# Audio keys and values made ahead in the delta stage and kept in DRAM, with the cross-attention step written in another order

## The chip, the cores and the metric

The kernel runs on one core of one Trainium2 chip. The metric is the device time of one execution in microseconds (us), from one profiled execution and from timed runs. A core has five engines that run their own instruction streams and wait for each other on semaphores: TensorE (PE in the profile; PEld are its weight loads), VectorE (DVE), ScalarE (ACT), GpSimd (POOL) and SyncE (SP), which here issues every DMA.

## The reference

Six blocks run one after the other on x of 16 x 256 x 128 floats, each followed by a layer norm of x plus the block's result: a state-space scan, a self-attention, an expert layer, a delta rule ("delta"), a cross-attention ("cross") and a second expert layer. The two blocks of this change are:

```
# delta rule, 8 heads of 16 channels seen as planes: vector work, token after token
k, q, v = short_conv(x @ Wk.T + bk), ...      # then norms, a recurrence over blocks, an average
o = o2b_weighted_delta_rule(k, q, v, b); o = o * rsqrt(mean(o*o) + 1e-6) * rms_w; return o @ Wout.T + bout

# cross-attention, 16 heads of 64; context is ctx_1024 (16 x 1601 x 128), not x
ctx_t, ctx_i, ctx_a = context[:, :77], context[:, 77:93], context[:, 93:]     # 1508 audio rows
sim = q @ (ctx_t @ Wk) + relative part; out  = softmax(sim) @ v + relative part
out = out + stream(Wk_ip, Wv_ip, ctx_i) * (tanh(alpha) + 1)
out = out + stream(Wk_ap, Wv_ap, ctx_a) * (tanh(beta) + 1)                    # the audio stream
return out @ Wo + bo
```

The audio keys and values (ctx_a times two 128 x 1024 matrices) depend on the inputs alone, not on x.

## The kernel before

**Delta stage** (`delta_stage`). Six blocks of code stand one behind the other, each with a barrier of all engines at its end: `project_and_convolve` (TensorE), `normalise`, `solve_blocks`, `recurrence` (VectorE), `average` (VectorE scans and multiplies, GpSimd makes inputs and adds outputs), `project_out` (TensorE). From `normalise` to `average` TensorE has nothing to do.

**Cross stage** (`cross_stage`). A loop over 16 batches, and in it 8 steps, one for each pair of heads p. A step overlaps two pairs. For the *next* pair, TensorE makes audio scores, transposed, in six groups of two key tiles (`scores`, L2196; 12 tiles of 128 keys). ScalarE copies each group to SBUF (`keep_scores`, L2367, "keep 0 to 5"), and VectorE keeps a running maximum (`peak`, L2546), then the maximum `best` (L2549). TensorE turns `best` (`turn_max`, L2206), VectorE reduces it to one negative maximum for each query (`negmax`, L2553), TensorE spreads that again over partitions (`spread_max`, L2216). For the *current* pair, VectorE adds that maximum to the scores (`shift`, L2563: two pieces for each of two heads, 8 and 4 tiles), ScalarE takes the exponentials (L2375), TensorE multiplies with the values (`attend`, L2232, piece 0 and 1), and GpSimd adds the exponentials up (L2477, L2481). The denominators of the pair before are inverted on ScalarE (L2380, L2382).

Between these stand "fills": small TensorE products that go through two PSUM banks (`fill`) in turn, so that a fill waits until the one two places before has been emptied. The lists are written out by hand: three fills of audio values ("v", L2068), three of audio keys ("k", L2059) in every step, three turned context tiles ("ct", L2087) a batch, and the text and image work in `SMALL`, by step: queries "tq", text keys "kt", text scores "s", text values "vc", turned probabilities "c", text outputs "cp", the output projection "out", the turned rows "xt". `by_dve` says which fills VectorE empties; ScalarE empties the others. Each engine goes through its list strictly in order; semaphores join them.

```
            if lead:
                turn_max(nq)
                make(b, *keys[2])
                spread_max(nq)
            if main:
                attend(b, p, 1)
```

## Time and profile before

| | |
|---|---|
| three timed runs | 7190.99, 7204.62, 7209.19 us (median 7204.62) |
| the profiled execution: its own time, its span | 7200.04 us, 7198.3 us |
| delta stage's vector blocks (`normalise` to `average`) | about 1827 to 2595 us |
| cross stage, first and last `best` of its 128 pairs | 2739.9 and 6523.1 us |
| busy in the whole span: PE, DVE, ACT, POOL | 73%, 59%, 45%, 37% |
| mean granted TensorE clock | 0.878 |

A row of a timeline gives a start, a length, the engine, the line, what it writes and reads, and in brackets how long the engine had been idle and what released it. Matmul records of float32 come in two for each matmul of the program. The granted clock is a share of 2.4 GHz: TensorE stands at 0.5 or at 1.0 of it, and a stretch between shows a mix. What the execution spends outside of its span is 1.7 us.

### The profile page before, as it was taken

The page shows a single profiled execution, that of the slowest core. Times are in us where ns is not written, and L with a number is a line of the kernel's source. Part 1 is how long each engine was busy: PE and PEld are TensorE (multiplying, and loading weights), DVE is VectorE, ACT ScalarE, POOL GpSimd, SP SyncE. Part 2 cuts the span into 40 slices and gives each one's busy share as a digit, 9 for nine tenths or more (in the row PEclk, how much of TensorE's full clock was granted, in tenths as well). Part 3 has the DMA queues.
Part 4 walks back from the last instruction along what each step waited for, and adds up shares of the span by engine and source line. Part 5 has one row for each costly group of instructions (what it writes and reads, how often), then busy time and mean ns, then how long its engine had stood idle before and what let it go on. Part 6 is the DMA issues. An engine that isn't in the chain of part 4 may idle for free. (4 is left out here: it accounts for less than half of the span.)

```text
span 7198.3 us, 99810 instructions
## 1 busy us (share of the span) xinstructions
PE 5256.0 (73%) x32914; PEld 3589.3 (50%) x32914; DVE 4268.1 (59%) x5019; ACT 3254.6 (45%) x5357; POOL 2697.5 (37%) x1959
## 2 busy tenths in 40 slices
PE   6777799958100037888888888888888888885898
PEld 3444688847100034555555555555555555554576
DVE  7888544434898955556555655565556555654212
ACT  4555444411000005555555555555555555552334
POOL 4444100000002824555555555555555555553000
PEclk8888899979555568999999999999999999996899
DMA  0000000020000011000000000000000000000000
GB/s 16 7 8 8 19 9 11 8 76 30 0 0 2 0 43 40 25 11 23 17 25 11 22 18 25 11 20 20 25 11 20 20 25 11 20 15 18 12 9 15
DMA packets 255912, 127.00 MB, mean 18 GB/s; under 512 B 143610, under 2 KB 248530, under 8 KB 253266
## 3 DMA queue, kind: packets, MB, share of 16 engines
q1 hardware_dynamic: 255569, 122.27, 6.2%
q8 instruction: 235, 3.85, 0.2%
q14 instruction: 108, 0.88, 0.0%
HBM read 71.52 MB, written 50.72 MB: 17 GB/s over the span
## 5 line engine op out<-in xcount | busy, mean ns | idle before, releaser
L2477 POOL TENSOR_TENSOR cross_part<-cross_part,cross_sT 128x512 f32<-128x512 f32 (+2 forms) x1280 | 1345.9, 1056 | 150.2 <-ACT cross_sT L2375 69.9
L2196 PE MATMUL cross_ps_s<-cross_qT,cross_kT 64*128 64x256 f32 x6144 | 888.2, 417 | 328.0 <-ACT cross_sT L2367 213.5
L2367 ACT ACTIVATE cross_sT<-cross_ps_s 128x1024 f32<-128x1024 f32 x768 | 781.7, 1018 | 589.4 <-PE cross_ps_s L2196 589.4
L2563 DVE TENSOR_TENSOR cross_sT<-cross_sT,cross_ps_m 128x2048 f32<-128x2048 f32 (+1 forms) x512 | 884.3, 1748 | 135.2 <-PE cross_ps_m L2216 135.2
L2546 DVE TENSOR_TENSOR cross_run<-cross_run,cross_ps_s 128x1024 f32<-128x1024 f32 x512 | 623.7, 1218 | 539.8 <-ACT cross_sT L2367 537.4
L2196 PEld LDWEIGHTS cross_ps_s<-cross_qT,cross_kT 64*128 64x128 f32 x6144 | 571.1, 195 | 643.9 <-DVE cross_run L2546 372.1
L2477 POOL TENSOR_TENSOR cross_part<-cross_sT 128x512 f32<-128x512 f32 x256 | 325.7, 1272 | 1474.9 <-ACT cross_sT L2375 1457.3
L2375 ACT ACTIVATE cross_sT<-cross_sT 128x2048 f32<-128x2048 f32 (+1 forms) x512 | 758.8, 1482 | 163.5 <-DVE cross_sT L2563 146.6
L2232 PE MATMUL cross_ps_u<-cross_sT,cross_v 128*64 128x256 f32 (+1 forms) x6144 | 765.9, 401 | 5.4 <-DVE cross_oT L2568 5.4
L1696 PE MATMUL dout_ps<-dout_w,delta_o 128*128 x512 | 63.3, 288 | 792.4 <-DMA dout_w<-in_delta_out_dram 782.8
L2232 PEld LDWEIGHTS cross_ps_u<-cross_sT,cross_v 128*64 128x64 f32 (+1 forms) x6144 | 439.5, 144 | 338.1 <-issue 164.9
L2059 PE MATMUL cross_fill<-cross_ctxT,cross_w_ka 128*128 128x512 f32 x768 | 469.3, 700 | 13.1 <-ACT cross_sti L2349 12.4
L361 POOL TENSOR_TENSOR scan_hc<-scan_h,scan_c_sb 128x1024 f32<-128x1024 f32 x128 | 301.9, 2358 | 441.2 <-DVE scan_h L698 441.2
L1696 PEld LDWEIGHTS dout_ps<-dout_w,delta_o 128*128 128x128 f32 x512 | 61.8, 203 | 794.1 <-issue 794.1
L2068 PE MATMUL cross_fill<-cross_w_va,cross_ctxT 128*128 128x128 f32 x3072 | 447.7, 289 | 0.0
L2068 PEld LDWEIGHTS cross_fill<-cross_w_va,cross_ctxT 128*128 128x128 f32 x3072 | 374.6, 192 | 130.1 <-issue 90.3
L2546 DVE TENSOR_TENSOR cross_run<-cross_sT,cross_ps_s 128x1024 f32<-128x1024 f32 x128 | 156.3, 1221 | 364.7 <-ACT cross_sT L2367 364.7
L1587 POOL TENSOR_TENSOR davg_a<-delta_u,delta_planes 128x4096 f32<-128x4096 f32 x8 | 120.7, 15089 | 635.2 <-DVE delta_u L1622 635.2
L2349 ACT ACTIVATE cross_kT<-cross_fill 128x512 f32<-128x512 f32 x384 | 227.7, 593 | 232.1 <-PE cross_fill L2059 232.1
L698 DVE TENSOR_TENSOR_SCAN scan_h<-scan_ps_d,scan_drive 128x512 f32<-128x512 f32 x256 | 298.5, 1207 | 7.8 <-DVE scan_drive L686 2.6
L3024 DVE SCALAR_TENSOR_TENSOR moe_x<-experts_ps_y,moe_prob,moe_x 128x128 f32 x256 | 72.3, 344 | 385.3 <-PE experts_ps_y L2967 385.1
L1006 ACT ACTIVATE self_prob<-self_ring,self_negmax 128x256 f32<-128x256 f32 (+1 forms) x512 | 209.2, 426 | 196.4 <-DVE self_negmax L1058 195.6
(362 smaller groups left out, 9943.8 us busy)
## 6 DMA issues: line engine op xcount, KB each, us to landing
skew_rel_dram<-cross_skew SPq DMA_DIRECT2D x16, 1632.0 KB, 5.5
cross_cs<-in_ctx_dram SPq DMA_DIRECT2D x16, 704.0 KB
cross_skew<-skew_rel_dram SPq DMA_DIRECT2D x16, 616.0 KB, 4.7
skew_prob_dram<-cross_pcat SPq DMA_DIRECT2D x16, 616.0 KB, 5.5
ffn_w<-in_ffn_w_dram SPq DMA_DIRECT2D x32, 256.0 KB, 2.9
experts_w<-in_moe_w_dram SPq DMA_DIRECT2D x16, 256.0 KB, 3.0
dproj_wpad<-in_delta_w_dram SPq DMA_DIRECT2D x1, 3000.0 KB, 10.2
cross_pcat<-skew_prob_dram SPq DMA_DIRECT2D x16, 152.0 KB, 3.9
```

The lines of the kernel that those rows point to most:

```text
L361: nc.gpsimd.tensor_tensor(hc[:, g % 4, :, :, :], h[:, q, :, :, :], bc(c_sb[:, q, :, :], 2, HALF), ALU.mult)\
L698: nc.vector.tensor_tensor_scan(h[:, q, i, :, :].rearrange("p m t -> p (m t)"), ps_d[i][:, :, :].rearrange("p m t -> p (m t)"), drive[:, q, ...
L2059: nc.tensor.matmul(bank[:, :], w["ka"][:, p * P:(p + 1) * P], ctxT[:, i * SPAN:(i + 1) * SPAN], start=True, stop=True).then_inc(fill_ps, 1)
L2068: mm = nc.tensor.matmul(bank[:, t * P:(t + 1) * P], ctxT[:, at:at + P], w["va"][:, p * P:(p + 1) * P], start=True, stop=True)
L2196: mm = nc.tensor.matmul(ps_s[g % 2][:, o, i, :], kT[p % 2][rows, kt * P:(kt + 1) * P], qT[rows, p, :], start=True, stop=True)
L2232: mm = nc.tensor.matmul(ps_u[rows, 0, :], v[p % 2][0:m, kt, rows], sT[p % 2][0:m, o, kt, :], start=(kt == 0), stop=(kt == AT - 1), skip_gr ...
L2349: return nc.scalar.activation(dst, src, ACT.Copy)
L2367: nc.scalar.activation(sT[p % 2][:, :, SG_T * g:SG_T * g + SG_T, :], ps_s[g % 2][:, :, :, :], ACT.Copy)\
L2375: nc.scalar.activation(tiles, tiles, ACT.Exp).then_inc(exps, 1)
L2477: nc.gpsimd.tensor_tensor(dst, left, right, ALU.add).then_inc(parted, 1)
L2546: nc.vector.tensor_tensor(run[:, :, :, :], best_yet, ps_s[g % 2][:, :, :, :], ALU.max).then_inc(peaked, 1)
L2563: nc.vector.tensor_tensor(tiles, tiles, bc(ps_m[:, o, :], 1, hi - lo), ALU.add).then_inc(shifted, 1)
```

## The change

The audio keys and values of all batches and pairs are made in the delta stage, in one block that replaces `normalise`, `solve_blocks`, `recurrence` and `average` (`solve_and_average`). VectorE's and GpSimd's instructions there stay the same in kind, number and order; `u` and `o` take the places of `v` and `kb`, and the scratch tiles share one arena. Beside them TensorE makes 816 fills (a batch: 3 of turned context, 24 of keys, 24 of values, each filling one of 8 PSUM banks), ScalarE copies each to a store slot, and SP stores them to the new DRAM tensors `keys` and `values`: a key fill is one store of 256 KB (3 slots), four value fills are one of 1 MB (2 slots), 201 MB in all. ScalarE puts the last steps of the average behind the values of batch 13. In the cross stage the fills "k", "v" and "ct" are gone, and SP loads keys and values of a pair, 768 KB each, into the same double buffers. The step is written in another order, the turned maximum becomes a fill ("mx"), the text work is spread over all eight steps in an early and a late list, the two halves of the exponentials' sum go to TensorE unadded (GpSimd's last add, L2481, goes).

```diff
-        with ExitStack() as inner:
-            normalise(nc, Scope(nc, inner, "dnorm"), inner, const, k, q, v, kb, eta)
...
-            average(nc, T, const, Scope(nc, inner, "davg"), inner, k, q, u, o)
+            solve_and_average(nc, T, const, Scope(nc, inner, "dkv"), k, q, v, kb[:, :, :], eta)
...
+    fills = [("ct", 0, i) for i in range(3)]
+    for b in range(B):
+        fills += [("k", b, p, i) for p in range(HP) for i in range(3)]
+        if b + 1 < B:
+            fills += [("ct", b + 1, i) for i in range(3)]
+        fills += [("v", b, h, t) for h in range(2) for t in range(AT)]
...
+    @block.sync
...
+            if f[0] == "k":
+                sp.wait_ge(kv_sb, n + 1)
+                sp.dma_start(T["keys"][b, p, :, 512 * i:512 * i + 512], kst[slot][:, :]).then_inc(keys_out[slot], 16)
+            if f[0] == "v" and f[3] % 4 == 3:
+                sp.wait_ge(kv_sb, n + 1)
+                sp.dma_start(T["values"][b, 4 * h:4 * h + 4, :, (t - 3) * P:(t + 1) * P].rearrange("a p n -> p a n"),
+                             vst[slot][:, :, :, :].rearrange("p a t n -> p a (t n)")).then_inc(values_out[slot], 16)
+    @block.tensor
+        for n, f in enumerate(fills):
+            wait_past(pe, kv_sb, n + 1 - KV_BANKS)
...
+    @block.scalar
+        act.wait_ge(weights_in, 48)
+        own.link(nc.scalar.activation(gains[:, :], gains[:, :], ACT.Tanh))
...
+            if f[0] == "k":
+                wait_past(act, keys_out[slot], 16 * use)
+            if f[0] == "v":
+                wait_past(act, values_out[slot], 16 * use)
+            act.wait_ge(kv_ps, n + 1)
+            nc.scalar.activation(dst, src, ACT.Copy).then_inc(kv_sb, 1)
+            if f == ("v", ROOT_BATCH, 1, AT - 1):
+                root()
...
+EARLY = {0: [("cp", 3)],
+         1: [("s", 0, 0), ("s", 0, 1)],
...
+         4: [("xt",), ("ti",)],
...
+LATE = {0: [("out", 0), ("out", 1)],
...
+        4: [("kt", 0), ("tq", 0)],
...
+        6: [("c", 0, 0), ("c", 1, 0), ("cp", 0), ("c", 0, 1), ("c", 1, 1), ("cp", 1)],
...
+            def next_keys(b, p):
+                    hold(sp, s_ps, (q + 2) * SGROUPS)
+                    load_keys(*((b, p + 3) if p + 3 < HP else (b + 1, p + 3 - HP)))
...
             def step(b, p, lead, main):      # TensorE
+                if lead:
+                    for g in range(3):
+                        scores(nb, np_, g)
+                if is_real(nq - 2):
+                    denominators(nq - 2, np_)
+                if main:
+                    make(b, *EARLY.get(p, []))
+                if lead:
+                    for g in range(3, SGROUPS):
+                        scores(nb, np_, g)
+                if main:
+                    attend(b, p, 0)
+                    make(b, *LATE.get(p, []))
+                if lead:
+                    make(b, ("mx", np_))
+                    spread_max(b, np_, nq)
+                if main:
+                    attend(b, p, 1)
```

ScalarE in the cross stage, step 5 of a batch, is shown first: what it did before (cross_sT are the scores of a pair, cross_ps_s the PSUM groups, cross_rden the denominators, cross_v and cross_kT the audio values and keys).

```order
L2367 ACTIVATE cross_sT<-cross_ps_s 128x2x512
L2375 ACTIVATE cross_sT<-cross_sT 128x2048
L2367 ACTIVATE cross_sT<-cross_ps_s 128x2x512
L2375 ACTIVATE cross_sT<-cross_sT 128x2048
L2349 ACTIVATE cross_v<-cross_fill 128x512
L2380 ACTIVATE cross_rden<-cross_ps_u 128x256
L2382 ACTIVATE cross_rden<-cross_rden 128x256
L2367 ACTIVATE cross_sT<-cross_ps_s 128x2x512
L2349 ACTIVATE cross_v<-cross_fill 128x512
L2367 ACTIVATE cross_sT<-cross_ps_s 128x2x512
L2375 ACTIVATE cross_sT<-cross_sT 128x1024
```

And the same place of ScalarE in the changed kernel, the step whole; L2388 writes queries and the last row text keys.

```order
L2449 ACTIVATE cross_sT<-cross_ps_s 128x2x512 x2
L2457 ACTIVATE cross_sT<-cross_sT 128x2048
L2449 ACTIVATE cross_sT<-cross_ps_s 128x2x512
L2457 ACTIVATE cross_sT<-cross_sT 128x2048
L2462 ACTIVATE cross_rden<-cross_ps_u 128x256
L2464 ACTIVATE cross_rden<-cross_rden 128x256
L2388 ACTIVATE cross_qT<-cross_fill 128x512 x2
L2449 ACTIVATE cross_sT<-cross_ps_s 128x2x512
L2457 ACTIVATE cross_sT<-cross_sT 128x1024
L2449 ACTIVATE cross_sT<-cross_ps_s 128x2x512 x2
L2457 ACTIVATE cross_sT<-cross_sT 128x1024
L2431 ACTIVATE cross_kti<-cross_fill 128x4x93
```

Six copies of keys and values left the step, and keep 1 moved ahead of the first exponential, keep 4 and 5 ahead of the last.

VectorE in the same step before, from the running maximum on (cross_ps_m holds the spread maximum, cross_run and cross_best the running and the last maximum):

```order
L2546 TENSOR_TENSOR cross_run<-cross_run,cross_ps_s 128x1024
L2563 TENSOR_TENSOR cross_sT<-cross_sT,cross_ps_m 128x1024
L2546 TENSOR_TENSOR cross_run<-cross_run,cross_ps_s 128x1024 x2
L2549 TENSOR_TENSOR cross_best<-cross_run 128x512
L2590 TENSOR_REDUCE cross_pcat<-cross_pcat 128x16
L2553 TENSOR_REDUCE cross_negmax<-cross_ps_m 128x4
```

The same stretch of VectorE in the changed kernel:

```order
L2617 TENSOR_TENSOR cross_run<-cross_run,cross_ps_s 128x1024 x3
L2620 TENSOR_TENSOR cross_best<-cross_run 128x512
L2629 TENSOR_TENSOR cross_sT<-cross_sT,cross_ps_m 128x1024
L2656 TENSOR_REDUCE cross_pcat<-cross_pcat 128x16
L2384 TENSOR_REDUCE cross_negmax<-cross_fill 128x4
```

The last shift of the current pair moved behind `best`; the negative maximum is now read from a fill bank.

ScalarE in the delta stage of the changed kernel, from the scaled value weights on (delta_planes are k, q and v; dkv_bank the eight PSUM banks, dkv_kst and dkv_vst the store slots); before, these instructions stood in separate blocks and no copies between them:

```order
L1610 ACTIVATE dkv_wv<-dkv_wv,dkv_gains 128x1024
L1611 ACTIVATE dkv_arena<-delta_planes 128x4096
L1612 ACTIVATE dkv_arena<-delta_planes 128x4096
L1613 ACTIVATE dkv_arena<-delta_planes 128x4096
L1614 ACTIVATE dkv_arena<-delta_eta 128x512
L1616 ACT_TABLE_LOAD
L1616 ACTIVATE dkv_arena<-dkv_arena 128x1024
L1619 ACTIVATE dkv_arena<-dkv_coef 128x4096 x2
L1643 ACTIVATE dkv_ctxT<-dkv_bank 128x512 x3
L1643 ACTIVATE dkv_kst<-dkv_bank 128x512 x24
L1643 ACTIVATE dkv_ctxT<-dkv_bank 128x512 x3
L1643 ACTIVATE dkv_vst<-dkv_bank 128x4x128 x24
```

The squares that VectorE starts from now stand behind a load and a scaling of weights, and the copies of the fills behind the two fades (L1619).

## Rows read from the trace of the kernel before

**Rows 1.** Windows: busy us (instructions) of each engine, granted clock, DMA share, GB/s.
```profile
100.00:700.00 600.00, 439.17 (x1482) 247.55 (x1482) 534.73 (x635) 307.62 (x546) 245.20 (x104) 0.87 0.03 8
...
2760.00:6500.00 3740.00, 3132.96 (x21317) 1981.81 (x21315) 2202.65 (x1998) 2191.14 (x2906) 2066.64 (x1721) 0.95 0.07 19
```

**Rows 2.** The tile cross_best: min/median/max ns, first and last start.
```profile
L2549 DVE TENSOR_TENSOR cross_best<-cross_run x128: 691/1125/1205, 2739.9 to 6523.1; 128x512 f32<-128x512 f32 x128
```

**Rows 3.** Timeline of one step of the cross stage (step 5 of a batch).
```profile
3839.31 0.68 DVE L2553 TENSOR_REDUCE cross_negmax<-cross_ps_m 128x4 f32<-128x512 f32 x1
...
3840.05 1.12 PE L2216 MATMUL cross_ps_m<-const_ident,cross_negmax 128*128 128x128 f32 x4 [3.07 <-DVE cross_negmax L2553]
...
3841.29 4.49 DVE L2563 TENSOR_TENSOR cross_sT<-cross_sT,cross_ps_m 128x2048 f32<-128x2048 f32 x2 [1.30 <-PE cross_ps_m L2216]
...
3845.20 1.02 ACT L2367 ACTIVATE cross_sT<-cross_ps_s 128x1024 f32<-128x1024 f32 x1 [7.59 <-PE cross_ps_s L2196]
...
3846.12 1.90 ACT L2375 ACTIVATE cross_sT<-cross_sT 128x2048 f32<-128x2048 f32 x1
...
3847.92 1.01 ACT L2367 ACTIVATE cross_sT<-cross_ps_s 128x1024 f32<-128x1024 f32 x1
...
3850.62 0.60 ACT L2349 ACTIVATE cross_v<-cross_fill 128x512 f32<-128x512 f32 x1
...
3851.10 0.39 ACT L2380 ACTIVATE cross_rden<-cross_ps_u 128x256 f32<-128x256 f32 x1
...
3851.84 1.01 ACT L2367 ACTIVATE cross_sT<-cross_ps_s 128x1024 f32<-128x1024 f32 x1
...
3854.26 1.13 PE L2196 MATMUL cross_ps_s<-cross_qT,cross_kT 64*128 64x256 f32 x8 [1.79 <-ACT cross_sT L2367]
...
3858.97 3.67 PE L2232 MATMUL cross_ps_u<-cross_sT,cross_v 128*64 128x256 f32 x32
...
3860.53 1.22 DVE L2546 TENSOR_TENSOR cross_run<-cross_run,cross_ps_s 128x1024 f32<-128x1024 f32 x1 [1.37 <-ACT cross_sT L2367]
3861.79 1.13 DVE L2549 TENSOR_TENSOR cross_best<-cross_run 128x512 f32<-128x512 f32 x1
...
3864.19 0.67 DVE L2553 TENSOR_REDUCE cross_negmax<-cross_ps_m 128x4 f32<-128x512 f32 x1
```

**Rows 4.** Timeline: the start of another step, which TensorE entered busy.
```profile
4051.52 0.69 DVE L2553 TENSOR_REDUCE cross_negmax<-cross_ps_m 128x4 f32<-128x512 f32 x1 [1.08 <-PE cross_ps_m L2206]
...
4055.91 1.02 ACT L2367 ACTIVATE cross_sT<-cross_ps_s 128x1024 f32<-128x1024 f32 x1 [2.93 <-PE cross_ps_s L2196]
```

**Rows 5.** Groups by line from 3000 to 6300 us (110 steps): busy us, mean ns | idle before.
```profile
L2059 PE MATMUL cross_fill<-cross_ctxT,cross_w_ka 128*128 128x512 f32 x658 | 404.6, 703 | 11.7 <-ACT cross_sti L2349 11.1
L2068 PE MATMUL cross_fill<-cross_w_va,cross_ctxT 128*128 128x128 f32 x2640 | 385.2, 289 | 0.0
...
L2582 DVE TENSOR_REDUCE cross_small<-cross_sti 128x32 f32<-128x2464 f32 x14 | 38.1, 2720 | 8.3 <-ACT cross_sti L2431 8.3
...
L2431 ACT ACTIVATE cross_sti<-cross_sti 128x2976 f32<-128x2976 f32 x14 | 37.7, 2694 | 0.0
```

**Rows 6.** Timeline of the delta stage: the vector blocks' first and last instructions.
```profile
1828.95 3.62 ACT L1445 ACTIVATE dnorm_sq<-delta_planes 128x4096 f32<-128x4096 f32 x1 [1.79 <-PEq L55]
...
2563.82 8.80 POOL L1598 TENSOR_TENSOR delta_o<-delta_o,davg_a 128x4096 f32<-128x4096 f32 x1 [13.09 <-DVE davg_a L1633]
...
2590.53 4.42 DVE L1638 TENSOR_TENSOR delta_o<-delta_o,davg_rms 128x4096 f32<-128x4096 f32 x1
```

**Rows 7.** Groups by line, delta stage: float32 products at full clock.
```profile
L1389 PE MATMUL dproj_ps<-dproj_xT,dproj_wpad 128*128 x800 | 174.9, 382 | 2.6 <-DMA dproj_taps<-in_delta_taps_dram 1.9 <-ACT dproj_raw L1404 0.8
```

**Rows 8.** DMA issues: count, KB each, median us to landing.
```profile
skew_rel_dram<-cross_skew SPq DMA_DIRECT2D x16, 1632.0 KB, 5.5
...
ffn_w<-in_ffn_w_dram SPq DMA_DIRECT2D x32, 256.0 KB, 2.9
...
x_dram<-dout_x SPq DMA_DIRECT2D x16, 128.0 KB, 1.9
```

More of the change, by code:

```diff
@@ L1576, in average, with key_slot @@
     act_own = c.sem("act_own")
-    block = c.block()
+    weights_in = c.sem("weights_in")
+    weights_ready = c.sem("weights_ready")
+    ctx_in = [c.sem(f"ctx_in{i}") for i in range(3)]
+    kv_ps = c.sem("kv_ps")
+    kv_sb = c.sem("kv_sb")
+    keys_out = [c.sem(f"keys_out{i}") for i in range(KEY_SLOTS)]
+    values_out = [c.sem(f"values_out{i}") for i in range(2)]
+    fills = context_fills()
+    at_fill = {f: n for n, f in enumerate(fills)}
+    block = c.block()
+    def key_slot(b, p, i):
+        n = (b * HP + p) * 3 + i
+        return n % KEY_SLOTS, n // KEY_SLOTS
@@ L1584, in _ @@
+        for slot in range(KEY_SLOTS):
+            sp.wait_ge(keys_out[slot], 16 * (B * HP * 3 // KEY_SLOTS))
+        for slot in range(2):
+            sp.wait_ge(values_out[slot], 16 * (B * AT // 4))
     @block.gpsimd
@@ L1620, in _ @@
         own.link(nc.vector.memset(tiny[:, :], NORM_EPS))
+        for i in range(2):
+            dve.wait_ge(squared, i + 1)
+            nc.vector.tensor_reduce(norm[:, i, :], sq[:, i, :, :].rearrange("p d n -> p n d"), AX, ALU.add).then_inc(lengths, 1)
+        dve.wait_ge(expd, 2)
+        own.link(nc.vector.tensor_scalar(ee, ee, 1.0, None, ALU.add))
+        own.link(nc.vector.reciprocal(eta[:, :], ee))
+        own.link(nc.vector.tensor_scalar(ev, ev, 1.0, None, ALU.add))
+        own.link(nc.vector.reciprocal(ev, ev))
@@ L2439, in turn @@
                 own.settle()
-            keep(-1, *[f for f in OF_NEXT if f not in step_fills(HP - 1) or f[0] == "tq"])
-            step(-1, HP - 1, True, False, [])
+            keep(-1, *OF_NEXT)
+            step(-1, HP - 1, True, False)
             cycles(act, turn)
```

579 lines of the change are left out of this document (289 added, 290 removed).

## The prediction

> **What bounds the kernel now.** I read the windows first. In the cross stage, 3740 us of the span, no engine is full: PE 84%, DVE 59%, ACT 59%, POOL 55% [rows 1]. So a chain through several engines sets the step. The tile `best` gives its length: 127 steps in 3783 us, 29.79 us each [rows 2]. Then I followed one step in the timeline [rows 3], 24.88 us from one negative maximum (3839.31) to the next (3864.19), with little text work in it. The chain is: negmax, spread, the first shift at +1.98, and ScalarE's keep 0 at +5.89, because `attend` and two score groups stand in front of it on TensorE. From there ScalarE has hardly a gap until the last keep: keeps of 0.92 us pitch, long exponentials of 1.80, two logarithm steps of 0.74, and copies of keys and values at 0.48 (3850.62 to 3851.10). Then peak 5 (+21.22), `best` (+22.48), turn, negmax. TensorE started this step after 3.07 us of idleness, and its four spreads took 1.12 us. In a step that it entered busy, keep 0 came at +4.39 [rows 4], 1.5 us sooner. I call these a cold and a warm start.
>
> In the delta stage the vector blocks take from about 1827.2 to 2595.0, 768 us [rows 6], with TensorE idle after 1828. Work put under them is free as long as it ends with them.
>
> **The cross step.** I walk the new order with the durations of [rows 3], times from negmax, cold start. Keep 0 +5.89, keep 1 +6.81, exponential +7.73, keep 2 +9.53, exponential +10.45, logarithms +12.25, keep 3 +12.99 to +14.01 (the logarithms and keep 2 stood at +11.79 and +12.53 before, but a value copy and then more copies behind each keep). Peak 3 ends +15.27, which frees the bank for scores 5 (1.13), so keep 5 is +16.5 to +17.5; ScalarE puts an exponential and keep 4 in that gap. Peak 5 to +18.8, `best` (1.05) to +19.85, the last shift (half of a long one's 2.24, so 1.2) to +21.06, negmax +21.1. The turn (0.65) lies under the last shift, and `attend` (3.67) from +16.45 ends at +20.1, just in time. So 21.1 cold and 19.6 warm, against 24.9 and 23.4: 3.8 us less in a step without text. GpSimd's twelve adds stay, its thirteenth goes, and it is not on this chain.
>
> Text work. Before, a step costs 29.79 - 24.1 (half of the starts cold) = 5.7 us above a bare one. After, I walk it item by item. Early items on ScalarE stand ahead of keep 3 and push it by their copies, about 6 us a batch. Late items stand between `attend` and the turn on TensorE, and where there are two or more, their banks are freed by ScalarE only behind its last exponential, about 1.1 us after the last shift. That delays negmax by about 2.8, 3.8, 5.0, 3.4, 8.3, 1.4, 10.4 and 3.2 us in steps 0 to 7 (sum 38). Step 4 is the one that gets worse: the last shift now precedes the last exponential, then two copies, then the text exponentials of 2.69 us, then VectorE's sums of 2.72 and about 1.5 more [rows 5]. 44 us a batch is 5.5 a step, as before within my error. So the spread over steps by itself brings nothing; the order and the missing copies do.
>
> TensorE loses key and value fills of 404.6 + 385.2 us in 110 steps, 7.2 a step [rows 5], of 29.79 x 0.84 = 25, and 17.9 of 26 us leave it near 70% busy. At 73% busy the granted clock was 0.87 in another stage, at 84% it was 0.95 here [rows 1]. I add 0.6 us a step for more cold starts and slower products: 20.35 + 5.5 + 0.6 = 26.5. Bounds: nothing (25.9), and 1.6 (27.5), every start cold and `attend` late. Gain: 127 x (29.79 - 26.5) = 418 us, bounds 291 to 494.
>
> The loads of 768 KB twice a step are issued more than a step ahead; a store of 1632 KB takes 5.5 us [rows 8], so even behind the skew transfers they land in time. SP waits in order: in step 2 the skew waits stand ahead of the next keys, and in step 5 `skew_probs` ahead of the next values. What stands behind has at least one more step of room.
>
> **The delta stage.** TensorE: 800 records of 256 columns took 174.9 us, 0.219 each, at full clock [rows 7]. A fill of 512 columns is two records of double length, 0.875 us. A batch of 48 such and 3 turned fills (0.7) is 44 us. ScalarE's copy has 0.48 pitch, half of that. The stores: no row shows 256 KB from SBUF to DRAM. It lies between 1.9 us for 128 KB out and 2.9 for 256 KB in [rows 8]; I take 2.4. A key slot goes round in copy 0.60, store 2.4, two semaphores 0.2, and three slots give 1.07 us a key fill. A value slot takes four fills and a store of 1 MB, between 2.9 and 5.5, say 4.5; two slots, filled from full banks at 0.48, go round in 6.8 us for eight fills, less than TensorE's 7.0, so 0.875. A batch: 24 x 1.07 + 24 x 0.875 + 2 = 49 us. Bounds: 44 (TensorE alone), and 60 (each store as slow as 5.5 for a megabyte and 2.9 for keys, with queueing between them).
>
> The Trainium skill, "DMA: Bandwidth & Descriptors", section "Anatomy of one DMA", puts a transfer at about 2.0 us plus its bytes over 436 GB/s. By it the key store is an estimated 2.6 us, a key fill 1.13 and the batch 51; the 1.9 us row for 128 KB agrees roughly (its fit: 2.3).
>
> The block's end is then a maximum of two chains. VectorE's: `added` last at 2572.6, +745 after the block's start; the weights' load and tanh stand ahead of ScalarE's squares, about +8, and three barriers (one shows as 1.79 us of idleness before the first square [rows 6]) and a load of coefficients of some 3 us go from the path, about -6 together: +747. The copies': they start behind the fades, at about +36, and 14 batches of 49 end at +722. So ScalarE waits for VectorE at +747, the roots take 13.5 (2572.6 to the last multiplication's start at 2590.5, less one such of 4.4 [rows 6]), and the remaining 102 fills, 8 of them waiting in banks, need 94 x 0.96 = 90 and the last store 5: +858. That is 90 us more than 768. With 44 a batch it is +850 (82 more), with 60 it is 36 + 840 + 13.5 + 113 + 5 = +1008 (240 more). The two batches behind the roots cover nothing; VectorE has 10 us of work left under them.
>
> The cross stage's start loses the wait for scaled weights and about nine fills, but has 2.3 MB more to load: -5.
>
> **Sum** against the profiled execution's own 7200.0 us: -418 + 90 - 5 = 6867. The median of the shown runs, 7204.6, stands 0.06% above it; I say 6870.
>
> **Rivals.**
> *A, fills at a slow pace (ends slower).* If stores wait in each other's way, ScalarE holds the banks, TensorE idles and falls to half clock, and each fill costs its 1.75 us. Then 816 x 1.75 + 55 = 1483, 715 more than 768, and the kernel takes 7200 - 423 + 715 = 7490. It decides from 1.4 us a fill on, where the block grows by the 423 us gained elsewhere. For it: 201 MB of stores, half of them in pieces of 256 KB, and no row of such traffic. Against it: the store row of 1632 KB in 5.5 us is 300 GB/s, and 201 MB at that rate are 670 us, inside the block.
> *B, fills at 1.1 to 1.3 us.* The block ends 170 to 330 later than before, total 6950 to 7110. For it: the same queueing, mild.
> *C, cross at its lower bound, fills at TensorE's pace.* -494 + 82 - 5: 6780; if text items hide better behind ScalarE's gaps than I walked (another 1 us a step), 6650.
> *D, TensorE cold through the cross stage.* Spread, `attend`, scores 0 and 5, the turn at half speed lengthen a step by some 4.5 us beyond my 0.6 (rows 3 against 4 show 1.5 for the start alone): the gain falls to nothing and the block's 90 stays, 7140 to 7290. The Trainium skill, "TensorE: Matmul & The Clock Gate", section "HAM oscillation", says that waits between bursts can return the array to half clock again and again. Against it: with pauses of 2 to 4 us in almost every step the stage had 0.95 [rows 1].
> *E, the change hides nothing* since keys and values were not on the chain: 7290, the block's 90 alone. Against it, ScalarE copies stand in its gapless stretch [rows 3].
>
> **How the numbers follow.** Chances: my forecast (6760 to 6950) 0.54, C 0.17, B 0.18, A 0.04, D 0.05, E 0.02. The range from 6660 to 7080 leaves out A, D, E and the ends of B and C. 0.3% is 21 us, about what a measurement of this kernel can tell from no change. Slower by more: A and most of D and E, 0.08; within it 0.02; faster 0.90.
>
> **What would show each step.** The changed profile should show `best` to `best` 26.5 us on average, steps of about 20 us without text; step 4 no shorter than 27; VectorE busy nearly as before in the delta block; its copies at 0.9 to 1.1 us pitch; ScalarE waiting for `added` before the roots; a block of about 858 us; a granted clock between 0.85 and 0.95 in the cross stage. Wrong would be: key stores landing after more than 3 us, loads of keys or values that scores wait for, or a granted clock under 0.8 in cross.

## The result and the profile after

The changed kernel takes 7029.4 us (median of four runs, 7017.5 to 7036.1) against 7202.7 us (7191.0 to 7209.2) beside it: a ratio of 0.9759, 95% interval 0.974 to 0.9778. It is faster by 173 us. 6870 was forecast, a gain of 330; direction and range held, and about half of the gain did not come.

The page of the profiled execution (7017.5 us) gives the engines' busy time and the granted clock in 40 slices:

```profile
span 7015.7 us, 95638 instructions
...
PE 5345.3 (76%) x31122; PEld 3520.1 (50%) x31122; DVE 4282.2 (61%) x5018; ACT 3278.6 (47%) x5361; POOL 2518.2 (36%) x1831
...
PEclk8888899978999968888888888888988888886999
```

Three stretches of that span, in the columns of [rows 1]: the delta block while fills are made, the time between the last fill ahead of the roots and the roots, and the cross stage:

```profile
1830.00:2466.00 636.00, 603.00 (x1523) 274.83 (x1524) 593.14 (x471) 412.34 (x724) 156.84 (x11) 0.97 0.78 296
2467.00:2588.00 121.00, 6.66 (x16) 2.66 (x14) 106.28 (x10) 8.27 (x8) 86.53 (x6) 0.54 0.04 16
...
2760.00:6300.00 3540.00, 2559.24 (x17933) 1619.65 (x17933) 2224.82 (x2026) 1788.24 (x2124) 1892.94 (x1599) 0.86 0.24 74
```

TensorE is full beside VectorE's delta work (95% of 636 us) and then has nothing for 121 us. In the cross stage it is 72% busy at a granted clock of 0.86, where it had 84% and 0.95 [rows 1].

The tile `best`, as in [rows 2]:

```profile
L2620 DVE TENSOR_TENSOR cross_best<-cross_run x128: 691/723/1239, 2809.2 to 6339.6; 128x512 f32<-128x512 f32 x128
```

These two starts divide the result. The first `best` comes 69.3 us later than before: that is the delta block and the cross stage's start. The 127 steps take 3530.4 us, 27.80 each, 252.8 less than 3783.2. Behind the last `best` 676.1 us remain, 0.9 more. Together -182.6, the difference of the two spans. Forecast were +85 and -418.

The chain inside the cross step, averaged over 14 batches (112 steps, 27.95 us on average) by subtracting each step's negative maximum from the starts and ends in the trace; the first two lines are the forecast's walk, which had no text work in it:

```
                        scores 0  keep 0  keep 3  attend 0        last shift  turn of  next negative
                        starts    starts  starts  starts / ends   ends        best     maximum
walk, cold start          -        5.89   12.99   16.45 / 20.1     21.06       -        21.1
walk, warm start          -        4.39   11.49                    19.56                19.6
measured, all steps      4.29      5.55   13.32   17.42 / 22.32    21.92      25.66     27.95
  step 0 (of a batch)    5.39      6.57   13.65   17.59 / 22.21    22.35      25.82     27.17
  step 1                 3.28      4.46   12.73   16.96 / 22.11    21.30      24.63     26.48
  step 2                 5.12      6.65   14.55   19.01 / 24.39    23.35      26.11     30.23
  step 3                 5.45      6.89   15.17   19.12 / 23.71    23.56      25.62     27.02
  step 4                 3.27      4.45   11.93   16.35 / 21.75    20.74      24.43     31.92
  step 5                 5.28      6.46   14.49   17.98 / 21.65    22.76      23.39     24.07
  step 6                 3.28      4.46   11.54   15.48 / 20.63    20.05      30.00     30.80
  step 7                 3.27      4.45   12.49   16.85 / 22.12    21.22      25.24     25.92
```

The delta block begins as before, at 1827.6, and project_out's first instruction stands at 2677.2, 849.6 later. Its timeline (ctx copies, keys, the squares of the average L1624, the first fills behind the roots, project_out):

```profile
1860.39 1.55 ACT L1643 ACTIVATE dkv_ctxT<-dkv_bank 128x512 f32<-128x512 f32 x3
...
2575.37 3.62 ACT L1624 ACTIVATE dkv_arena<-delta_kb 128x4096 f32<-128x4096 f32 x1 [106.89 <-POOL delta_kb L1576]
...
2588.66 1.55 ACT L1643 ACTIVATE dkv_kst<-dkv_bank 128x512 f32<-128x512 f32 x3
...
2589.29 15.48 PE L1597 MATMUL dkv_bank<-dkv_ctxT,dkv_wk 128*128 128x512 f32 x32 [115.63 <-ACT dkv_kst L1643]
...
2677.22 6.92 POOL L1767 MEMSET dout_w<- 128x8192 f32 x1 [101.88 <-POOLq L55]
```

ScalarE's copies of 14 batches ended at 2467, a batch in 43.3 us (the 714 copies from 1860.4 to 2466.9, by 14). Then it waited 106.9 us for the last add on GpSimd, and TensorE, its eight banks full, for ScalarE. The remaining 102 fills came behind the roots and hid under nothing, with 93 us of idleness on VectorE. The stores (DMA issues: count, KB each, median us to landing):

```profile
keys_dram<-dkv_kst SPq DMA_DIRECT2D x384, 256.0 KB, 2.0
values_dram<-dkv_vst SPq DMA_DIRECT2D x96, 1024.0 KB, 4.1
```

### The profile page after: what moved, and what is told of

The parts are those of the page before. It is cut to its first block and busy times, and to the rows that moved or that the text cites. A ratio compares the mean times of both kernels' runs of the same rounds, so it can differ in the third digit from the quotient of the medians.

```text
span 7015.7 us, 95638 instructions
## 1 busy us (share of the span) xinstructions
PE 5345.3 (76%) x31122; PEld 3520.1 (50%) x31122; DVE 4282.2 (61%) x5018; ACT 3278.6 (47%) x5361; POOL 2518.2 (36%) x1831
## 5 line engine op out<-in xcount | busy, mean ns | idle before, releaser
L2325 PE MATMUL cross_ps_u<-cross_sT,cross_v 128*64 128x256 f32 (+1 forms) x6144 | 958.8, 476 | 4.0 <-DVE cross_oT L2634 4.0
L2325 PEld LDWEIGHTS cross_ps_u<-cross_sT,cross_v 128*64 128x64 f32 (+1 forms) x6144 | 521.6, 173 | 412.9 <-issue 299.4
L1597 PE MATMUL dkv_bank<-dkv_ctxT,dkv_wk 128*128 128x512 f32 x768 | 336.3, 598 | 139.2 <-ACT dkv_kst L1643 115.6
L1565 POOL TENSOR_TENSOR dkv_arena<-delta_planes 128x4096 f32<-128x4096 f32 x8 | 121.0, 15129 | 639.7 <-DVE delta_planes L1721 639.7
L2309 PE MATMUL cross_ps_m<-const_ident,cross_negmax 128*128 128x128 f32 x512 | 105.0, 340 | 311.4 <-DVE cross_negmax L2384 311.4
L1601 PE MATMUL dkv_bank<-dkv_wv,dkv_ctxT 128*128 128x512 f32 x768 | 334.8, 594 | 4.8 <-ACT dkv_kst L1643 4.7
L1597 PEld LDWEIGHTS dkv_bank<-dkv_ctxT,dkv_wk 128*128 128x128 f32 x768 | 147.0, 192 | 325.6 <-issue 152.6
L1643 ACT ACTIVATE dkv_kst<-dkv_bank 128x512 f32<-128x512 f32 x384 | 227.9, 599 | 152.9 <-DMA keys_dram<-dkv_kst 128.4
L3058 ACT ACTIVATE experts_hT<-experts_ps_h,experts_b 128x512 f32<-128x512 f32 x256 | 173.7, 687 | 245.3 <-PE experts_ps_h L3022 245.2
L564 PE MATMUL scan_ps_y<-scan_hc,const_ident 128*128 128x512 f32 x512 | 281.9, 678 | 3.9 <-POOL scan_hc L361 3.8
```

Source lines behind the costliest of these rows:

```text
L564: mm = nc.tensor.matmul(ps_y[:, :, :], ident[:, :], hc[:, g % 4, i, :, :], start=(g == 0 and i == 0), stop=(g == GROUPS - 1 and i == SG - 1))
L1597: mm = nc.tensor.matmul(out[:, :], wk[:, p * P:(p + 1) * P], ctxT[b % 2][:, 4 * i:4 * i + 4, :].rearrange("p t n -> p (t n)"), start=True, ...
L1601: mm = nc.tensor.matmul(out[:, :], ctxT[b % 2][:, t, :], wv[:, 512 * h:512 * h + 512], start=True, stop=True)
L2325: mm = nc.tensor.matmul(ps_u[rows, 0, :], v[p % 2][0:m, kt, rows], sT[p % 2][0:m, o, kt, :], start=(kt == 0), stop=(kt == AT - 1), skip_gr ...
```

## The experiments

All start from the changed kernel. "Less" and "more" are each ratio less 0.9759, times 7202.7 us. A step that "lost" time got shorter. With intervals of 0.002 on either side, differences under some 20 us are not told from none.

### 1. The roots behind batch 15

```diff
-ROOT_BATCH = 13
+ROOT_BATCH = 15
```

> ROOT_BATCH 15 for 13: ScalarE reaches its last steps of the average behind the copies of all 16 batches, not of 14. In the changed kernel a batch of fills took 43.3 us (51 copies), so 14 batches were copied at 2467 and ScalarE then waited 106.9 us for the last add of GpSimd at 2575. Theory 1 (the fills go at TensorE's pace, the wait is real slack): the two last batches, 87 us, fit under it, they end near 2556, the wait shrinks to about 20 us, and project_out starts some 74 us sooner: 7029 - 74 = 6955. Theory 2 (the copies and stores behind the roots hide something that project_out would wait for, its loads or barriers): the gain is under 40 us, 6990 or more.

Measured: 6946.3 us, ratio 0.9642 (0.9626 to 0.9658), 84 us less. The wait for GpSimd shrank, and everything behind the roots was gone:

```profile
2575.54 3.62 ACT L1624 ACTIVATE dkv_arena<-delta_kb 128x4096 f32<-128x4096 f32 x1 [24.79 <-POOL delta_kb L1576]
```

Theory 1 stands, theory 2 falls. The project_out block begins at 2601.0 and not at 2677.2, so 76 of the 82 us by which the delta block had grown were in the choice of the batch. The first `best` comes at 2731.9 us, 8 us ahead of the kernel before, since the start of the cross stage got shorter too.

### 2. The loads of keys and values

```diff
-                sp.dma_start(kT[p % 2][:, :], T["keys"][b, p]).then_inc(k_in[p % 2], 16)
+                n = AT * P if isinstance(b, int) and b == 0 and p < 2 else P
+                sp.dma_start(kT[p % 2][:, 0:n], T["keys"][b, p, :, 0:n]).then_inc(k_in[p % 2], 16)
```

The values' load is cut in the same way, so this kernel leaves out most of the keys and values.

> The loads of keys and values in the cross stage bring 64 KB instead of 768 KB, except for the first two of each, so later pairs compute with stale keys and values; number, order and semaphores of the transfers stay. Forecast's view (the loads are issued more than a step ahead and nothing waits for them): within 15 us of 7029. Rival (the 200 MB read beside the products are part of what the cross step lost, by late landing or by slowing the transfers of the skew): faster by more than 30 us, 7000 or less.

Measured: 7022.7 us, ratio 0.9752 (0.9734 to 0.977), 5 us less, inside what cannot be told. 200 MB of loads are hidden, as forecast; the rival falls.

### 3. Products in TensorE's wait

Clock theory against order theory: what lengthened the tail of the step, from the last shift's end to the negative maximum (6.0 us, walked at 4.75)? The clock theory blames work at half clock behind TensorE's wait, the order theory what stands ahead of the negative maximum on VectorE.

```diff
+            def warm(b, p, nq, count):
...
+                bank = take_bank(b, items[0])
+                for _ in range(count):
+                    nc.tensor.matmul(bank[:, :], ident[:, :], w["q"][:, 0:SPAN], start=True, stop=True)
...
+                        if g == SGROUPS - 1:
+                            warm(b, p, nq, 3)
                         scores(nb, np_, g)
```

> Three products of 512 columns (0.875 us each at full clock) into the next fill bank, in TensorE's wait of about 3.3 us ahead of scores 5; their result is overwritten. Clock theory: the tail of a step, last shift to negative maximum, took 6.0 us where 4.75 was forecast, because TensorE comes out of that wait and does attend piece 0 partly at half clock (4.9 us on average where 3.67 is its length at full clock). Then attend 0 comes back to 3.7, the step falls by 1.2 us to about 26.6, and the kernel to 7029 - 150 = 6880. Order theory (VectorE's text work and the last exponential stand ahead of the negative maximum, whatever TensorE does): attend gets shorter but the time falls by less than 50 us. Should the three products come too late they delay scores 5 by up to 2 us and the kernel gets slower by up to 250.

Measured: 6993.4 us, ratio 0.9715 (0.9693 to 0.9736), 32 us less. The same `attend` piece 0 in step 1 of a batch; first the changed kernel, with what stood ahead of it:

```profile
3744.22 2.08 PE L2298 MATMUL cross_ps_s<-cross_qT,cross_kT 64*128 64x256 f32 x8 [3.52 <-DVE cross_run L2617]
...
3746.23 5.23 PE L2325 MATMUL cross_ps_u<-cross_sT,cross_v 128*64 128x256 f32 x32
```

And with the products:

```profile
3737.61 2.31 PE L2346 MATMUL cross_fill<-cross_w_q,const_ident 128*128 128x512 f32 x5
...
3739.85 1.13 PE L2298 MATMUL cross_ps_s<-cross_qT,cross_kT 64*128 64x256 f32 x8
...
3740.91 3.67 PE L2325 MATMUL cross_ps_u<-cross_sT,cross_v 128*64 128x256 f32 x32
```

Out of 3.5 us of idleness the eight products of scores 5 take 2.08 us and not 1.13, half clock (1.2 GHz), and `attend` is at half clock for its first part: 5.23 for 3.67. With work ahead of them both are at full length. So the first half of the clock theory is shown, and `attend` ended 1.0 us sooner on average (21.31). The second half is not: only 0.28 us a step came back (27.52 from `best` to `best`). Steps 1 to 4 and 7 lost 0.6, 1.2, 1.6, 2.3 and 1.9 us, but step 0 grew by 3.5, step 5 by 0.9 and step 6 by 1.5. In step 6 TensorE then waits 3.6 us for VectorE's far sums, and its text products run at half clock (1.82 us for eight, 1.06 before): the cold stretch had moved. In step 0, at the turn of the loop over batches, TensorE stands still with nothing that releases it, here in the middle of scores 0:

```profile
3698.64 0.70 PE L2298 MATMUL cross_ps_s<-cross_qT,cross_kT 64*128 64x256 f32 x4 [2.47 <-issue]
3702.53 4.64 PE L2298 MATMUL cross_ps_s<-cross_qT,cross_kT 64*128 64x256 f32 x20 [3.19 <-issue]
```

The changed kernel has the first of these two stalls (2.0 to 2.55 us in 13 of 14 batches) and not the second. The kernel before has the first too, 2.1 to 2.6 us in 13 of 14 batches, so the change did not bring it:

```profile
3692.44 1.09 PE L2196 MATMUL cross_ps_s<-cross_qT,cross_kT 64*128 64x256 f32 x6 [2.31 <-issue]
```

What it is was not tried.

### 4. The products in five steps only

```diff
-                        if g == SGROUPS - 1:
+                        if g == SGROUPS - 1 and p in (1, 2, 3, 4, 7):
                             warm(b, p, nq, 3)
```

> The three products of 512 columns ahead of scores 5 stand only in steps 1, 2, 3, 4 and 7. With them in all steps attend piece 0 took 3.67 us everywhere (4.9 before), those five steps got 0.6, 1.2, 1.6, 2.3 and 1.9 us shorter, 7.6 together, but step 0 grew by 3.5 (TensorE stood 3.2 us longer at the loop's turn, in the middle of scores 0, with nothing that released it), step 5 by 0.9 and step 6 by 1.5. Clock theory: without the three bad places 7 us a batch remain, 110 us: 6920. If the gains of those steps are only time that the next places take back: 6990 as with all eight.

Measured: 7008.3 us, ratio 0.9737 (0.9717 to 0.9756), 16 us less, which is not told from none. The five steps lost 5.3 us a batch together, and step 0 (+2.0) and step 5 (+3.3, its `attend` now 5.66 us where it had been 3.67) took it back. The second stall of experiment 3 is gone and the gain did not come all the same. The forecast of 110 us falls: in this kernel time won on TensorE in one place was taken back in another.

### 5. The last shift between the last two peaks

```diff
                 ahead(4)
+                lower(1, 1)
                 ahead(5)
-                lower(1, 1)
```

> VectorE's last shift stands between the last two peaks instead of behind best; VectorE was idle there for 1.26 us on average, and the shift takes 1.21. ScalarE's order is unchanged. Theory of the released banks (a late fill waits until ScalarE, behind its last exponential, has emptied the one two places ahead; that exponential starts at +21.95 because the last shift is the last work of VectorE): the exponential starts at about +18.8, the late fills wait less, steps 0, 1, 6 and 7 get 1 us or more shorter, 5 to 8 us a batch, 80 to 130 us in all, 6900 to 6950. Clock theory and the theory of VectorE's text work: TensorE gets to the turn no sooner, since attend and the late products stand ahead of it, so within 30 us of 7029.

Measured: 6969.8 us, ratio 0.9669 (0.9649 to 0.9689), 65 us less by the ratios and 37 between the two profiled spans: below what the theory of the released banks gave (80 to 130), above the other's 30. The last exponential starts at +18.71 for +21.95. Of the steps named, only step 6 gained its 1.6 us (its bank waits are there: 30.80 to 29.23); step 2 gained 1.5, steps 0 and 3 grew by 0.5 and 0.7. The mechanism is right for one step of four.

### 6. The negative maximum ahead of VectorE's text work

```diff
                 if main:
-                    between(b, p)
-                if lead:
+                    between(b, p, lead)
+                elif lead:
                     keep(b, ("mx", np_))
...
                 keep(b, *LATE.get(p, []))
+                if lead:
+                    keep(b, ("mx", (p + 1) % HP))
                 if p == 0 and later:
                     statistics(b - 1)
```

> VectorE's negative maximum stands ahead of its text work of the step (layer norm of the batch before in steps 0 and 1, text scores and text maximum in 2 and 3, text sum in 4) instead of behind it. From TensorE's turn of best to the negative maximum the changed kernel took 1.35, 1.85, 4.12, 1.40, 7.49, 0.68, 0.80 and 0.65 us in steps 0 to 7. Theory of VectorE's text work: all above 0.65 is its, 13 us a batch; behind the negative maximum it lies partly under the spread, attend piece 1 and the first two keeps, so 8 to 13 us a batch come back, 130 to 200 us in all, 6830 to 6900, most of it in step 4 (31.9 to 26) and step 2 (30.2 to 27). Clock theory: what stands on VectorE there is not what makes the tail long, and the text work only moves in front of the first shift: within 50 us of 7029.

Measured: 6798.9 us, ratio 0.9442 (0.9413 to 0.9471), 228 us less, more than the 130 to 200 expected, `best` to `best` 26.11 us. The end of step 4 in the changed kernel: TensorE's turn is done at 3836.34, and VectorE stands before the text sum, which waits for ScalarE's text exponential, with the negative maximum behind it:

```profile
3835.74 0.60 PE L2267 MATMUL cross_fill<-const_ident,cross_best 128*128 128x128 f32 x4
...
3836.43 2.67 ACT L2506 ACTIVATE cross_sti<-cross_sti 128x2976 f32<-128x2976 f32 x1
3839.14 2.72 DVE L2648 TENSOR_REDUCE cross_small<-cross_sti 128x32 f32<-128x2464 f32 x1 [7.25 <-ACT cross_sti L2506]
...
3843.23 0.68 DVE L2384 TENSOR_REDUCE cross_negmax<-cross_fill 128x4 f32<-128x512 f32 x1
```

And with the edit:

```profile
3760.35 0.60 PE L2267 MATMUL cross_fill<-const_ident,cross_best 128*128 128x128 f32 x4
...
3760.99 0.69 DVE L2384 TENSOR_REDUCE cross_negmax<-cross_fill 128x4 f32<-128x512 f32 x1 [3.88 <-PE cross_fill L2267]
3761.05 2.67 ACT L2506 ACTIVATE cross_sti<-cross_sti 128x2976 f32<-128x2976 f32 x1
...
3763.75 2.72 DVE L2648 TENSOR_REDUCE cross_small<-cross_sti 128x32 f32<-128x2464 f32 x1 [2.07 <-ACT cross_sti L2506]
```

From turn to negative maximum 6.9 us became 0.04. Step 4 fell from 31.9 to 23.9, step 2 from 30.2 to 24.2, step 3 from 27.0 to 24.3, and step 5, where the text sum now holds the first shift (first exponential at +9.2 for +8.3), grew from 24.1 to 26.9. No other single edit that was tried brought as much.

Not all of it need be VectorE's wait. With TensorE idle for less time between the turn and the spread, the cold starts went: in the changed kernel the four spreads ran at half clock in 42 of 112 steps (1.1 us for 0.65), here in none, and keep 0 of steps 2, 3 and 5 came at +4.82, +4.46 and +4.46 for +6.65, +6.89 and +6.46. How the 228 us divide between the wait and the clock was not run apart.

### 7. The first exponential ahead of keep 0

```diff
+                weigh(0, 0)
                 ahead(0)
                 ahead(1)
-                weigh(0, 0)
                 ahead(2)
```

> ScalarE takes the first exponential of a pair ahead of keep 0 and keep 1 instead of behind them. In the changed kernel ScalarE stands idle before keep 0, which starts at +5.55 on average, while the first long shift ends at about +3.9 warm and +4.3 cold. If ScalarE's gapless stretch from keep 0 to keep 3 sets the step, as the forecast walked it, the 1.8 us exponential comes out of that stretch: keep 0 is later by about 1.2 where TensorE enters warm and by nothing where cold, so a step gets 0.6 to 1.8 us shorter, 80 to 220 us in all, 6810 to 6950. Rival: TensorE (scores 5, attend, late items) and VectorE (its two long shifts, 4.5 us, then its peaks) set the step and the keeps only moved: within 30 us, or slower by the 1.2 us in half of the steps, up to 7110.

Measured: 6879.9 us, ratio 0.9556 (0.953 to 0.9583), 146 us less, in the middle of the first range. Keep 0 went from +5.55 to +6.18 and keep 3 from +13.32 to +12.59. ScalarE's stretch is on the chain, as walked.

### 8. Six copies put back

```diff
                 weigh(0, 1)
+                extra(0, 1)
...
+                extra(2)
                 ahead(3)
+                extra(3)
                 weigh(1, 0)
                 ahead(4)
+                extra(4, 5)
                 ahead(5)
```

> Six copies of 128x512 on ScalarE, 0.48 us pitch, are put back into every step of the changed kernel, about where the key and value copies stood before: two behind the second exponential, one on each side of keep 3, two behind keep 4. They write to a tile that nobody reads. It measures what the copies' absence brings, by itself. Forecast's walk (ScalarE's stretch is on the chain): four of them stand in it, 1.9 us, and the two behind keep 4 lie in the gap of about 1.4 us ahead of keep 5 and add at most 0.5: a step 1.9 to 2.4 us longer, 240 to 300 us in all, 7270 to 7330. If all six are on the chain: 2.9 us, 7395. If the step is set by TensorE instead: under 60 us, below 7090.

Measured: 7300.9 us, ratio 1.0139 (1.012 to 1.0158), 274 us more, `best` to `best` 30.03, as the walk gave (240 to 300) and 1.4% above the kernel before. Keep 5 came 2.2 us later. In the new order the copies' absence is worth 2.2 us a step; 2.0 us is all that the change gained in it. The granted clock from 2760 to 5800 us was 0.82 with the copies and 0.86 without, so some of the clock's price may be in the 2.2.

### 9. Four edits together

Edits 1, 5 and 6, and in step 6 the far sums ahead of peak 3:

```diff
                     normalise(q - 1, (p - 1) % HP)
+                if main and p == STEP_SUMS:
+                    far_sums(b)
...
+         6: [("c", 0, 0), ("c", 1, 0)],
...
-        6: [("c", 0, 0), ("c", 1, 0), ("cp", 0), ("c", 0, 1), ("c", 1, 1), ("cp", 1)],
+        6: [("cp", 0), ("c", 0, 1), ("c", 1, 1), ("cp", 1)],
```

The line `6: [("c", 0, 0), ("c", 1, 0)],` is in EARLY, the two behind it are in LATE.

> The changed kernel with four edits together: ROOT_BATCH 15; the negative maximum ahead of VectorE's text work; the last shift between the last two peaks; and in step 6 VectorE's two far sums ahead of peak 3 instead of behind the last shift, with the first two turned probability products made early. Each of the first three alone gave -83, -230 and -60 us against the changed kernel. In step 6 the products of the probabilities waited for the far sums (2.8 us idle at +23) although their inputs had been ready at +8; that step should fall from 31 to about 27, 60 us over the batches. If the edits act on different waits, the sum stands: 7029 - 83 - 230 - 60 - 60 = 6600. If the shift's and the far sums' gain is the same wait as the negative maximum's, 6650 to 6720.

Measured: 6696.1 us, ratio 0.9299 (0.9282 to 0.9315), 331 us less than the changed kernel. The three known edits alone give 377 by their own sizes; they were not run together without the fourth. Step 6 took 31.4 us (30.8 in the changed kernel, 29.2 with edit 5 alone), because TensorE waits for the far sums all the same, now with scores 3 behind:

```profile
3733.09 1.94 PE L2233 MATMUL cross_fill<-const_ident,cross_pcat 128*126 128x128 f32 x8 [7.33 <-DVE cross_pcat L2663]
```

Keep 3 of that step came at +19.1 instead of +11.5. The fourth edit gained nothing in its step: it moved the wait.

### 10. Six edits

Edits 1, 5, 6 and 7, the far sums one by one behind the first two peaks of step 6 with their products left late, and in step 5 SP's order:

```diff
                 next_values(b, p)
...
+                    if p == STEP_FAR:
+                        skew_probs(b)
                     next_keys(b, p)
```

> Six edits of the changed kernel: ROOT_BATCH 15; the negative maximum ahead of VectorE's text work; the last shift between the last two peaks; ScalarE's first exponential ahead of keep 0; in step 6 VectorE's two far sums right behind its first and second peak, and SP's transfers of the skewed probabilities in step 5 ahead of the keys' load instead of behind it. In the kernel with four edits (6696 us) step 6 had not shrunk (31.4 us): the far sums stood behind the fourth shift, TensorE waited 7.3 us for them with scores 3 behind. Now the products stay late, the sums are done by +13, and nothing waits for them: step 6 at 27 to 28. Sum: 6696 - 60 for step 6 - 110 for the exponential (150 alone, less where VectorE's text work now holds the first shift) = 6525. If the exponential's gain was the same wait as the others': 6600 to 6650.

Measured: 6716.8 us, ratio 0.9329 (0.931 to 0.9349), 21 us more than with four edits: the forecast of 6525 falls, and so does that of 6600. Edits 6 and 7 work against each other. VectorE's text work, moved behind the negative maximum, holds the first shift in steps 3 to 5, and the exponential, moved ahead of keep 0, passes that on: keep 0 at +7.75, +8.07 and +11.03 where it had been at +4.46.

### 11. The six edits and the products in five steps

> The six edits and the three products of 512 columns in steps 1, 2, 3, 4 and 7. Clock theory: attend piece 0 stays part cold without them (4.9 us), and it is now all the more on the chain, since the last exponential and VectorE's text work no longer are: 70 to 110 us below the six edits alone. If the six edits shortened TensorE's wait ahead of scores 5 below the 2.6 us that the products take, they delay scores 5 instead: 0 to 100 us slower than the six alone.

Measured: 6660.6 us, ratio 0.9257 (0.9239 to 0.9276), 52 us below the six alone, where the clock theory gave 70 to 110. Steps 1, 2, 6 and 7 lost 2.3, 1.6, 2.6 and 1.6 us, and steps 0, 3 and 4 grew by about 1 each.

### 12. The exponential first in five steps only

```diff
+                first = p not in (3, 4, 5)
+                if first:
+                    weigh(0, 0)
                 ahead(0)
                 ahead(1)
-                weigh(0, 0)
+                if not first:
+                    weigh(0, 0)
```

> The six edits with the products of 512 columns in steps 1, 2, 3, 4 and 7, and ScalarE's first exponential ahead of keep 0 only in steps 0, 1, 2, 6 and 7. In steps 3, 4 and 5 VectorE's text work of the step before, now behind the negative maximum, holds the first shift until +5.9 to +9.2, and with the exponential first keep 0 came at 7.75, 8.07 and 11.03 instead of 4.46, and keep 3 at 16.0, 14.6 and 19.1 where the kernel with four edits had 12.7, 11.9 and 15.4. If ScalarE's stretch sets these steps, they fall by 3.0, 2.5 and 3.5 us, 9 us a batch, 140 us in all: 6520. If the products ahead of scores 5 then hold steps 3 and 4 (keep 5 came at 20.5 and 19.3 with them, a us later than without): 6570. Not under 6640 if these steps are set by something else.

Measured: 6515.2 us, ratio 0.9051 (0.9029 to 0.9072), 145 us below the one before, where 140 were forecast. Steps 3, 4 and 5 lost 4.2, 3.2 and 2.2 us, step 0 lost 0.7 and step 6 grew by 1.6. This is the fastest version, 9.5% below the kernel before; its cross stage:

```profile
2760.00:5800.00 3040.00, 2508.55 (x18207) 1576.61 (x18205) 2149.20 (x1983) 1776.08 (x2094) 1903.76 (x1580) 0.95 0.27 83
```

## Why the prediction was right in kind and off by 160 us

**The cross term, 418 us forecast, 253 measured, below its bound of 291.** The walk's times hold up to the last shift: mean of cold and warm 20.35, with 0.75 of early text items 21.1, measured 21.92. The tail behind it was walked as 4.75 us (38 a batch) and measured 6.03 (48.3 a batch). By step the forecast delays were 2.8, 3.8, 5.0, 3.4, 8.3, 1.4, 10.4, 3.2 and the measured ones 4.8, 5.2, 6.9, 3.5, 11.2, 1.3, 10.8, 4.7.

The step that failed was the sentence "I add 0.6 us a step for more cold starts and slower products", with its upper bound of 1.6. In its place stand 2.1 us: 0.8 ahead of the last shift's end and 1.3 behind it. For the first part, keep 0 came 0.4 us later than the walk's mean of 5.14. The stall at the loop's turn, spread over eight steps, is 0.3 us of that; and three steps of eight start cold, one fewer than walked, but later, with keep 0 at +6.5 to +6.9 for +5.89. At keep 3 the lag is still 0.3 us. Then come scores 5, walked with 1.13 us and measured with 1.73 on average: they too stand behind TensorE's wait and run partly at half clock, and with experiment 3's products ahead of them they take 1.13 in all steps. So `attend` starts 1.0 us later than walked.

For the second part, `attend` piece 0 took 4.9 us, not 3.67, and its extra, 9.8 us a batch, is as large as the tail's excess of 10.0. By step the two do not match: in steps 3 and 6 `attend` was 0.9 and 1.5 us too long and the tail 0.1 and 0.4. Experiment 3 shows that the extra is the clock. It does not show that the clock is the price of the whole excess, since 0.28 of the 1.2 us came back when it was taken away. Which part of the tail is then lost to the clock alone stays open. What is shown is that in steps 2 and 4 VectorE would have held the negative maximum even with a faster TensorE, because there it came 4.1 and 7.5 us behind the start of the turn, against 0.65 to 0.8 in steps 5 to 7.

The forecast did not see the reason beforehand, though it had the trace: before, fills of values and keys stood in TensorE's order between the last score groups and ahead of `attend`. In the step of [rows 3]:

```profile
3855.32 1.12 PE L2059 MATMUL cross_fill<-cross_ctxT,cross_w_ka 128*128 128x512 f32 x2
3856.85 1.14 PE L2196 MATMUL cross_ps_s<-cross_qT,cross_kT 64*128 64x256 f32 x8 [0.40 <-DVE cross_run L2546]
3857.91 1.13 PE L2059 MATMUL cross_fill<-cross_ctxT,cross_w_ka 128*128 128x512 f32 x2
```

They left TensorE 0.3 us of idleness ahead of scores 5, on average over 112 steps; the changed kernel has 3.0. Scores 5 took 1.3 us there and `attend` piece 0 3.67, on average, against 1.73 and 4.9 now. The forecast took these fills as load removed and not as work that filled a wait.

The Trainium skill, "TensorE: Matmul & The Clock Gate", section "HAM oscillation", was cited for rival D; what it describes, a return to the low clock between bursts again and again, is what these rows show. It was set aside because before the stage had 0.95 with pauses of 2 to 4 us. That was evidence for the old order, in which the pauses stood elsewhere. Rival D's price of some 4.5 us was too high, and it did not fit its own range either: on top of 26.5 it makes a step of 31.0 us and a kernel of some 7440, where 7140 to 7290 were named; the clock was 0.86, between its levels, within the 0.85 to 0.95 that had been named.

**"The order and the missing copies do" the work.** Experiment 8 sizes the copies: 2.2 us of a step, while the whole change brought 2.0. If that size holds for the old order too, what the other parts of the step brought is about cancelled by what the clock and the longer tail took. The old order in the new kernel was not tried.

**"Step 4 no shorter than 27"**: 31.9, and 8.3 walked for 11.2 measured. The mechanism was named rightly, late exponential, then sums, then negative maximum; it was taken as given. Experiment 6 shows that it was not.

**The delta block, +90 forecast, +82 measured.** The key fill's round trip of 1.07 us was about right: the 24 copies of keys of a batch start 0.93 to 1.09 us apart (mean of a batch, the first 14). But it was added to the values' 0.875, and they follow at 0.73 to 0.85: with eight banks between them, TensorE was 95% busy while ScalarE waited 114 us in all for key stores (1830 to 2466 us). A batch is TensorE's, 43.3 us, not 49; the lower bound of 44 was the truth. A key store lands in 2.0 us at the median; 2.4 was taken. The Trainium skill's rule ("DMA: Bandwidth & Descriptors", section "Anatomy of one DMA") would have given an estimate of 2.6, further off; the section gives it for transfers that GpSimd issues, and here SyncE issues them. (A batch by that rule would be 50 us, not the 51 written.)

The last add of GpSimd ended at +747.7, as forecast (+747). ScalarE's wait for it was forecast as 25 us (722 to 747) and was 107. What stood behind it was forecast as 13.5 and 95 us and took 13.3 and 88.5. The terms as written make +855 (747, 13.5, 90 and 5), not +858, and +847 for the lower bound; rival B's paces, priced as A's is, make 185 and 348 us and not 170 and 330. Nothing hangs on these few us. That the roots could then stand behind batch 15 for 84 us was not seen.

**The cross stage's start, -5 forecast**, was -12: from project_out's first instruction (2677.2) to the first `best` (2809.2) 132.0 us, where there had been 143.4 (2596.5 to 2739.9).

**Loads that nothing waits for** hold, by experiment 2. Rivals A and B fall with the 43.3 us a batch, E with the 253 us gained in the cross stage and with experiment 8. Of C, the fills went at TensorE's pace as it said, and the cross stage did not. The sum by what was measured is -253 + 69 + 1 = -183, from 7198.3 to 7015.7 us of span.

## What to carry to other kernels

Work taken off an engine that is not full is not only a gain: here the removed products had filled a wait, and without them what followed it ran partly at half clock. Look at what stood in the wait, not only at the engine's share. Ask of every instruction on the chain what stands ahead of it in its engine's own order; one instruction moved ahead of work that nobody waited for brought 228 us, more than the change itself. And two edits that each gain alone may fight: a late shift did no harm until the exponential that waits for it stood ahead of the keeps.

When work is put under other work, time both sides: whichever ends early says where the join belongs.

## What the chip showed that had not been expected

TensorE stood idle for 2.0 to 2.55 us a batch at the turn of the loop, with no release shown, and for 3.19 us more, in the middle of a group of products, in the kernel whose loop has 24 matmuls more; with 15 more (experiment 4) only the first of the two stands there. That is 0.3 us a step in the changed kernel and 0.6 in the other. The kernel before has the first stall as well (2.3 us on average in 13 of 14 batches), so it is in the 29.79 us of its step, but the walk of the new step held no term for it.

Transfers of 296 GB/s over 636 us, most of them stores and half of those in pieces of 256 KB, left TensorE 95% busy at a granted clock of 0.97, and a key store at 2.0 us to landing at the median.

Taking the cold stretch away in one place let TensorE fall to half clock in another: 1.0 us a step gained in `attend`, 0.28 kept.
